# Two-layer graph network: attention weights of two source blocks in one VectorE instruction, counts laid out source block first

**Trace summary.** How to read it: one execution, slowest core, us unless ns; L and a number is a source line. 1 busy time by engine, 2 the same in 40 slices (tenths; PEclk the granted TensorE clock), 3 DMA queues, 4 the chain that set the end, 5 groups by cost and what they waited for, 6 DMA issues and landing times.

```text
span 2257.6 us, 36988 instructions
## 1 busy us (share of the span) xinstructions
PE 2085.8 (92%) x14122; PEld 1748.3 (77%) x14122; DVE 1564.8 (69%) x3175; ACT 1625.7 (72%) x3879; POOL 89.5 (4%) x90
## 2 busy tenths in 40 slices
PE   5779999999999999999999999991899999999998
PEld 4568888878888887888888888870788888888886
DVE  7689989999989989989989989884122222222222
ACT  3468888879888788889779789887555555555553
POOL 5111000010001001000000000000000000000000
PEclk9869999999999999999999999995899999999998
DMA  6022112112112112112112112105243344334441
GB/s 177 11 100 96 51 63 89 61 61 89 50 63 98 44 70 96 46 67 91 43 70 91 44 68 91 43 10 209 84 144 133 133 146 154 133 133 141 150 142 46
DMA packets 64514, 204.96 MB, mean 91 GB/s; under 512 B 11341, under 2 KB 50587, under 8 KB 51787
## 3 DMA queue, kind: packets, MB, share of 16 engines
q1 hardware_dynamic: 59851, 195.88, 23.6%
q0 software_dynamic: 2800, 5.33, 0.9%
q10 hardware_dynamic: 1680, 1.31, 0.4%
HBM read 110.99 MB, written 91.51 MB: 90 GB/s over the span
## 4 chain that ended last, share of the span: by engine, by line
PE 62%; DVE 32%; DMA 2%; issue 2%; ACT 2%; DVEq 0%; SPq 0%; ACTq 0%
PE ps_a L1828 24%; DVE tl L1372 8%; PE ps_q L1753 7%; DVE ohl L1357 7%; DVE tl L1378 7%; PE ps_a L1753 7%; PE ps_k L1753 6%; PE ps_m L1753 6%; DVE ohk L1360 6%; PE ps_o L1791 4%; PE ps_h L1763 1%; PE ps_t L1743 1%; DMA f_in<-x1d 1%; PE ps_t L1783 1%; PE ps_o L1743 1%
## 5 line engine op out<-in xcount | busy, mean ns | idle before, releaser
L1828 PE MATMUL ps_a<-halves,tur 128*128 128x512 f32 x2401 | 579.9, 398 | 57.2 <-ACT tur L1634 57.2
L1828 PEld LDWEIGHTS ps_a<-halves,tur 128*128 128x128 f32 x2401 | 449.3, 189 | 150.6 <-issue 57.6
L1571 ACT ACTIVATE tl<-tl,q 128x384 f32<-128x384 f32 (+1 forms) x833 | 501.3, 602 | 83.6 <-DVE tl L1372 81.3
L1372 DVE SCALAR_TENSOR_TENSOR tl<-K,q,K 128x384 f32<-128x384 f32 (+1 forms) x833 | 497.2, 597 | 88.0 <-PE ps_a L1753 25.1
L1378 DVE SCALAR_TENSOR_TENSOR tl<-tl,Cr 128x384 f32<-128x384 f32 (+1 forms) x833 | 446.3, 536 | 1.8 <-ACT tl L1571 1.2
L1580 ACT ACTIVATE djunk<-Cr 128x384 bf16<-128x384 bf16 (+1 forms) x833 | 424.7, 510 | 0.1
L1753 PE MATMUL ps_q<-hv,tl 128*128 128x257 f32 x1274 | 390.2, 393 | 17.6 <-DVE tl L1378 14.7
L1753 PE MATMUL ps_m<-hv,tl 128*128 128x257 f32 x1176 | 363.4, 391 | 12.4 <-DVE tl L1378 9.7
L1753 PE MATMUL ps_k<-hv,tl 128*128 128x257 f32 x1176 | 361.7, 389 | 13.2 <-DVE tl L1378 11.2
L1753 PE MATMUL ps_a<-hv,tl 128*128 128x257 f32 x1176 | 362.2, 390 | 10.5 <-DVE tl L1378 7.9
L1416 DVE TENSOR_TENSOR usum<-ps_a,ulo 128x256 f32<-128x256 f32 x49 | 20.8, 425 | 477.1 <-ACT ulo L1645 477.1
(11 more groups left out here) (172 smaller groups left out, 1626.2 us busy)
## 6 DMA issues: line engine op xcount, KB each, us to landing
countd<-Cr SPq DMA_DIRECT2D x49, 1568.0 KB, 5.4
ctb<-countd SPq DMA_DIRECT2D x49, 1568.0 KB, 6.8
x1d<-dx SPq DMA_DIRECT2D x49, 128.0 KB, 1.8
f_in<-x1d SPq DMA_DIRECT2D x7, 896.0 KB, 5.3
ux<-x1d SPq DMA_DIRECT2D x49, 128.0 KB, 2.2
dx<-in_x SPq DMA_DIRECT2D x48, 128.0 KB, 2.1
out<-uy SPq DMA_DIRECT2D x48, 128.0 KB, 1.7
xa<-in_x SPq DMA_DIRECT2D x2, 1536.0 KB, 19.2
```

Source lines behind the costliest of these rows:

```text
L1372: V.scalar_tensor_tensor(out=tl[:, t % NT, 0:n * W], in0=K1[c % 2][:, 0:n * W], scalar=q8[:, u:u + 1], in1=K2[c % 2][:, 0:n * W], op0=ALU. ...
L1571: A.activation(tl[:, t % NT, 0:n], tl[:, t % NT, 0:n], ACT.Exp, bias=q2[:, u:u + 1]) \
L1828: last = TE.matmul(ps_a[b % 2][:, 0:2 * D], tur[j][:, v, :], halves[:, u, :], start=(u == 0), stop=(u == NK - 1))
```

**Starting point.**

- median of 3 runs: 2255.2 us (2254.1 to 2257.92)
- the profiled execution, its own time: 2259.45 us
- its span in the profile: 2257.6 us
- PE (TensorE) busy: 2085.8 us, 92%
- DVE (VectorE) busy: 1564.8 us, 69%
- ACT (ScalarE) busy: 1625.7 us, 72%
- 600 to 900 us (300 us of the first layer): PE, DVE, ACT busy: 287.97, 279.84, 253.27 us
- the same stretch: granted clock, DMA share: 0.99, 0.19
- chain that ended last: PE, DVE, DMA: 62%, 32%, 2%

**Task.**

```python
# x: (6250, 256) f32; src, dst: (200000,) int32, sorted by dst
h = jnp.maximum(_layernorm(x, axis=-1), 0.0)
x = x + _L0_gnn_ref(h, Wv, bv, wq, bq, wk, bk, src, dst)     # first layer: attention
h = jnp.maximum(_layernorm(x, axis=-1), 0.0)
x = x + _L1_gnn_ref(h, W1, W2, b, src, dst)                  # second layer

def _L0_gnn_ref(x, Wv, bv, wq, bq, wk, bk, src, dst):
    h = x @ Wv + bv
    q = h @ wq + bq
    k = h @ wk + bk
    e = q[src] + k[dst]
    c = jnp.where(e > 0, e, 0.2 * e)
    m = jax.ops.segment_max(c, dst, num_segments=n)
    ex = jnp.exp(c - m[dst])
    s = jax.ops.segment_sum(ex, dst, num_segments=n)
    return jax.ops.segment_sum(h[src] * (ex / s[dst])[:, None], dst, num_segments=n)
```

**Patch.**

`weights` now handles two source blocks in one instruction: 768 columns for an even `u` and the odd one behind it, issued at the step of the odd one (block 48 of each group goes alone). For that the two slots must be neighbours, so each group takes 50 places of the ring instead of 49 (`PL`, `place_of`), and a slot's last reader is worked out anew in `exponents`. Exponents, Exp and sums stay one source block at a time, but `sums` waits for the pair. `Cr` is laid out with the source block first and the six destination slots inside it; every access to it is rewritten, and the store of the counts of one destination block now reads 49 pieces of 256 bytes in each partition where it read one run of 12,544 bytes. The second layer's first loads, whose buffers lie where `Cr` lay, also wait for the last of `degrees`.

```diff
--- before.py
+++ after.py
@@ -16,6 +16,8 @@
 LV = 32
 NT = 8
 LA = 4
+NP = -(-NK // 2)
+PL = 2 * NP
 BG = 16
 BB = GK // BG
 BANK_G = 4
@@ -235,7 +237,7 @@
         l1_from = lay[0]
 
         hv, hv_at, _ = place("hv", [W, NK, D + 2])
-        Cr, cr_at, _ = place("Cr", [W, 2 * CB, NK, W], bf16)
+        Cr, cr_at, _ = place("Cr", [W, NK, 2 * CB, W], bf16)
         tl, tl_at, _ = place("tl", [W, NT, CB * W])
         ohl = [put(f"ohl{h}", [W, BG // 2, W, 2], bf16) for h in range(2)]
         ohk = [put(f"ohk{h}", [W, BG // 2, KW, 2], bf16) for h in range(2)]
@@ -1079,6 +1081,12 @@
         def tile_no(c, u):
             return NK * c + u
 
+        def place_of(c, u):
+            return (PL * c + u) % NT
+
+        def pair_no(c, u):
+            return NP * c + u // 2 + 1
+
         def made_by(c, u, i):
             return NK * CB * c + len(chunk(c)) * u + i + 1
 
@@ -1122,7 +1130,7 @@
 
             def store_counts(b):
                 sp.wait_ge(Z["cb_read"], BANKS * (b + 1))
-                sp.dma_start(countd[b].rearrange("p (u s) -> p u s", s=W), Cr[:, b % (2 * CB), :, :]) \
+                sp.dma_start(countd[b].rearrange("p (u s) -> p u s", s=W), Cr[:, :, b % (2 * CB), :]) \
                     .then_inc(Z[f"ct_out{b % (2 * CB)}"], 16)
 
             def load_counts(b):
@@ -1155,6 +1163,7 @@
                     sp.wait_ge(Z[f"dxo{n}"], 16 * len(range(n, NK, 3)))
                 for n in range(2 * CB):
                     sp.wait_ge(Z[f"ct_out{n}"], 16 * len(range(n, NK, 2 * CB)))
+                sp.wait_ge(Z["deg_made_d"], NK * NCH)
                 for n in range(NK // FB):
                     if n >= 2:
                         sp.wait_ge(Z["c_made"], n - 1)
@@ -1361,21 +1370,22 @@
                                 keyv[:, 1, g0:g0 + BG].rearrange("p (g a) -> p g a", a=2).unsqueeze(2)
                                 .to_broadcast([W, BG // 2, KW, 2]), ALU.is_equal).then_inc(Z["oh_full"], 1)
 
-            def tile3(c, u):
-                n = len(chunk(c))
-                return tl[:, tile_no(c, u) % NT, 0:n * W].rearrange("p (b d) -> p b d", d=W)
-
             def exponents(c, u):
-                t, n = tile_no(c, u), len(chunk(c))
-                if t >= NT:
-                    dve.wait_ge(Z["w_used"], made_by((t - NT) // NK, (t - NT) % NK, len(chunk((t - NT) // NK)) - 1))
-                V.scalar_tensor_tensor(out=tl[:, t % NT, 0:n * W], in0=K1[c % 2][:, 0:n * W], scalar=q8[:, u:u + 1],
+                n, v = len(chunk(c)), u - NT
+                if v >= 0:
+                    dve.wait_ge(Z["w_used"], made_by(c, v, n - 1))
+                elif c:
+                    dve.wait_ge(Z["w_used"], made_by(c - 1, v + PL if v + PL < NK else v + PL - NT, len(chunk(c - 1)) - 1))
+                V.scalar_tensor_tensor(out=tl[:, place_of(c, u), 0:n * W], in0=K1[c % 2][:, 0:n * W], scalar=q8[:, u:u + 1],
                                        in1=K2[c % 2][:, 0:n * W], op0=ALU.add, op1=ALU.max).then_inc(Z["p_made"], 1)
 
             def weights(c, u):
-                n, s0 = len(chunk(c)), slots_of(c)
-                dve.wait_ge(Z["e_made"], tile_no(c, u) + 1)
-                V.scalar_tensor_tensor(out=tile3(c, u), in0=tile3(c, u), scalar=1e30, in1=Cr[:, s0:s0 + n, u, :],
+                n, s0, p0 = len(chunk(c)), slots_of(c), place_of(c, u)
+                v = min(u + 2, NK)
+                dve.wait_ge(Z["e_made"], tile_no(c, v - 1) + 1)
+                two = tl[:, p0:p0 + v - u, 0:n * W]
+                V.scalar_tensor_tensor(out=two, in0=two, scalar=1e30,
+                                       in1=Cr[:, u:v, s0:s0 + n, :].rearrange("p u b d -> p u (b d)"),
                                        op0=ALU.min, op1=ALU.mult).then_inc(Z["w_made"], 1)
 
             def maxima(c):
@@ -1462,7 +1472,8 @@
                             exponents(c, u + LA)
                         elif more:
                             exponents(c + 1, u + LA - NK)
-                        weights(c, u)
+                        if u % 2 or u + 1 == NK:
+                            weights(c, u - u % 2)
                         if u == FINISH_AT and c:
                             finish(c - 1)
                         if c and u in (FINISH_AT + 2, FINISH_AT + 4, FINISH_AT + 6):
@@ -1557,18 +1568,19 @@
                 b, r = m // BANKS, m % BANKS
                 act.wait_ge(Z["cb_full"], m + 1)
                 if r == 0 and b >= 2 * CB:
-                    act.wait_ge(Z["w_made"], NK * (b // CB - 1))
+                    act.wait_ge(Z["w_made"], NP * (b // CB - 1))
                     act.wait_ge(Z[f"ct_out{b % (2 * CB)}"], 16 * (b // (2 * CB)))
                     act.wait_ge(Z["deg_made_d"], NK * (b // CB - 1))
                 d0 = GD * BANK_G * r
-                A.activation(Cr[:, b % (2 * CB), :, d0:d0 + GD * BANK_G].rearrange("p h (g a) -> p h g a", a=GD),
+                A.activation(Cr[:, :, b % (2 * CB), d0:d0 + GD * BANK_G].rearrange("p h (g a) -> p h g a", a=GD),
                              cb[m % 2][:, 0:BANK_G * KW].rearrange("p (g h a) -> p h g a", g=BANK_G, a=GD), ACT.Copy) \
                     .then_inc(Z["cb_read"], 1)
 
             def exps(c, u):
                 t, n = tile_no(c, u), len(chunk(c)) * W
                 act.wait_ge(Z["p_made"], t + 1)
-                A.activation(tl[:, t % NT, 0:n], tl[:, t % NT, 0:n], ACT.Exp, bias=q2[:, u:u + 1]) \
+                at = tl[:, place_of(c, u), 0:n]
+                A.activation(at, at, ACT.Exp, bias=q2[:, u:u + 1]) \
                     .then_inc(Z["e_made"], 1)
 
             def degrees(c, u):
@@ -1577,7 +1589,7 @@
                     act.wait_ge(Z["cb_read"], BANKS * (chunk(c)[-1] + 1))
                 if tile_no(c, u):
                     act.wait_ge(Z["deg_made_d"], tile_no(c, u))
-                A.activation(djunk[:, 0:n, :], Cr[:, s0:s0 + n, u, :], ACT.Copy, accum_out=deg_p[:, u, c:c + 1]) \
+                A.activation(djunk[:, 0:n, :], Cr[:, u, s0:s0 + n, :], ACT.Copy, accum_out=deg_p[:, u, c:c + 1]) \
                     .then_inc(Z["deg_made_d"], 1)
 
             def key_rows(c):
@@ -1745,12 +1757,12 @@
                     last.then_inc(Z["cb_full"], 1)
 
             def sums(c, u):
-                t = tile_no(c, u)
-                pe.wait_ge(Z["w_made"], t + 1)
+                p = place_of(c, u)
+                pe.wait_ge(Z["w_made"], pair_no(c, u))
                 for i, b in enumerate(chunk(c)):
                     if u == 0 and b >= 4:
                         pe.wait_ge(Z["x1_made"], b - 3)
-                    TE.matmul(acc[b % 4][:, 0:D + 1], tl[:, t % NT, i * W:(i + 1) * W], hv[:, u, 0:D + 1],
+                    TE.matmul(acc[b % 4][:, 0:D + 1], tl[:, p, i * W:(i + 1) * W], hv[:, u, 0:D + 1],
                               start=(u == 0), stop=(u == NK - 1)).then_inc(Z["w_used"], 1)
 
             def levels(b, u0, u1):
@@ -1760,7 +1772,7 @@
                     if b >= CB:
                         pe.wait_ge(Z["kr_made"], 2 * (b // CB))
                 for u in range(u0, u1):
-                    last = TE.matmul(mx[:, at:at + LV], Cr[:, sl, u, :], steps[:, u, :], start=(u == 0), stop=(u == NK - 1))
+                    last = TE.matmul(mx[:, at:at + LV], Cr[:, u, sl, :], steps[:, u, :], start=(u == 0), stop=(u == NK - 1))
                 if u1 == NK:
                     last.then_inc(Z["n_made"], 1)
```

**Effect.** The edit cost 5.4% of the run time.

The change made the kernel slower by 5.5%: 2379.97 us (median of 4 runs, 2376.15 to 2381.99) against 2256.56 us of the kernel before on the same chips, a ratio of 1.0545 with a 95% interval of 1.0526 to 1.0565. That is 123 us. The prediction had the direction right, but its 2268 us and its range up to 2294 us were far too low.

What follows compares the result with a forecast made beforehand. VectorE and TensorE were taken to share the limit in each full group. Added terms of 1.85 us a group against 0.85 saved gave 1.0 us a group, some 15 us: 2268 us, range 2241 to 2294.

Steps and rivals of the forecast that it cites:

- the ring, one block shallower: Ring of 50 places a group: in effect one block shallower, said to cost nothing more in most groups.
- the late pair: Where TensorE runs dry, weights come one exponents pass plus the wider pass later: 0.53 + 0.4 = 0.9 us a group.
- The saved fixed cost: VectorE's weights: about 0.065 us saved per pair, some 13 pairs a group, 0.85 us, 14 us over 16 groups.
- Exponents ahead of `finish`: Group end: exponents of step 6 stand between TensorE's last sum and the first read of its banks, 0.53 us.
- The weights of step 2: Group start: these weights come after `finish` and no longer before it, about 0.4 us more on the path.
- The stores in small pieces: Stores of counts, 5.4 us each, get 49 times as many pieces; three pass in a group of over 80 us, expected hidden.

**Why the direction was right and the size wrong.**

**The main cause.** The kernel lost 123 us because the weights of the even block are issued one step later, and are given to TensorE only with the odd one's. The kernel before with only its scheduling changed in this way, and with instructions of 384 columns and the old layout kept, took 2381.2 us, ratio 1.0559, against 1.0545 for the full change. In steps: the late issue 63 us, the sums held until both are done 32 us, the ring of 50 places 18 us, the last two on each other 14 us. The changed kernel with the pair issued at the even step instead took 2261.8 us, ratio 1.0024, so with the even block on time all the rest of the change, the ring of 50 included, costs 5 us.

**Which step failed.** The prediction counted one place a group where TensorE runs dry and must wait about 0.9 us longer for a pair, and said that the ring, one block shallower, should cost nothing more. With that it came to 1.0 us a group, where 7.7 us were measured: the late pair cost 63 and 32 us in the steps above and not 0.9 us a group, some 14 us, and the ring 18 and 14 us more and not nothing. The direction was no luck, as the late pair was among the terms and proved to be the largest. (Its sum is also slightly off in itself: 1.0 us over 16 groups on 2255.2 us gives 2271 us and not 2268.) In the group that ends at 709 us in the changed kernel, the trace shows ten places where TensorE stood idle until weights came, 0.27 to 1.93 us each and 7.1 us together, and every other full group but the first and the last has ten or eleven. Most groups of the kernel before had four, 2.0 us together, and four of the groups a fifth of 1.85 us, so "one place" wasn't true even of that trace. Three of the ten:

```profile
626.40 0.70 PE L1765 MATMUL ps_a<-hv,tl 128*128 128x257 f32 x2 [1.40 <-DVE tl L1387]
630.67 0.70 PE L1765 MATMUL ps_a<-hv,tl 128*128 128x257 f32 x2 [0.60 <-DVE tl L1387]
...
665.72 0.70 PE L1765 MATMUL ps_a<-hv,tl 128*128 128x257 f32 x2 [0.72 <-DVE tl L1387]
```

The estimate treated VectorE's list and TensorE's list as two chains that meet once. They form a loop: VectorE's exponents wait for TensorE to free slots, its one-hots wait for TensorE's products of two rounds earlier, which stand behind sums in TensorE's list, and these sums wait for weights. The account that fits these rows is that in such a loop the two engines run free only by as many blocks as are published ahead, and that the late pair takes one of them away, 1.30 us of sums, where VectorE has just been released. No run varies that number by itself. Waits of VectorE's one-hots on TensorE, none in the waits of the kernel before from 600 to 900 us, became 13.3 us there (us in total, times, longest):

```profile
DVE ohl L1366 <- PE ps_o L1755: 13.3, 14, 1.6
```

**The saved fixed cost: right in size, worth nothing.** A pair was forecast to save 0.065 us and 14 us over the groups. In the chain the wide pass takes 0.87 us where two passes took 2 x 0.47, so 0.07 us are saved. But the kernel with all of the scheduling and two narrow passes took 2381.2 us, as fast as the one with the wide pass. The two traces show a gain and a loss that cancel. With the wide pass TensorE stood idle until weights came for 10 us less (127.4 us over the four banks against 137.5). And it ran at a lower granted clock: between 240 and 1500 us, 1 minus the granted clock, times 5 us, added over windows of 5 us, is 3.4 us in the kernel before, 10.3 us with the two late narrow passes, and 23.8 us in the full change, 14 us more. The mean clock of the runs agrees, 0.963 to 0.966 in the four with the wide pass and 0.969 to 0.970 in the four with narrow ones. Why the clock fell more often with the wide pass isn't shown. That VectorE pays a fixed cost per instruction, which one larger instruction pays once, is what the Trainium skill says (VectorE: DVE Perf Modes, on the TRN2 errata), and here 0.20 us for 128 columns against 0.47 for 384, and 0.87 for 768, agree.

**Exponents ahead of `finish`: right.** The forecast was that with 50 places a group the exponents of step 6 stand between TensorE's last sum and the reading of its banks. The changed kernel's timeline shows it, exponents at 618.36 and `v_den` behind them:

```profile
617.62 0.60 PE L1765 MATMUL ps_m<-hv,tl 128*128 128x257 f32 x2
...
618.36 0.61 DVE L1379 SCALAR_TENSOR_TENSOR tl<-K,q,K 128x384 f32<-128x384 f32 x1
618.89 0.15 DVE L1411 TENSOR_SCALAR v_den<-ps_q 128x1 f32<-128x1 f32 x1
```

TensorE's last sum ended at 618.22, so these exponents did not wait for it; they stand there because they are issued first. That term, 0.53 us, is about 8.5 us over 16 groups. The weights of step 2 come behind `finish` too, as was forecast (the pair 2, 3 starts at 621.12 us); what this costs by itself was not measured. But the ring of 50 cost 18 us where it was added to late narrow passes, and 14 us more once pairs were also released together. The end of a group shows where: the exponents from step 45 on, which are those of the next group, now wait for one block more, and the pair behind them then comes too late (chain of waits):

```profile
608.81 0.45 PE ps_m L1765 x2
...
609.36 0.62 DVE tl L1379
609.98 0.88 DVE tl L1387
...
610.90 0.70 PE ps_q L1765 x2
```

TensorE has one block of sums left, 1.30 us, and the two passes take 1.50.

**The stores in small pieces: right.** They were expected to be hidden. With the layout alone the kernel took 2257.6 us, ratio 1.0003 (0.9993 to 1.0012), though a store now lands after 9.2 us and not 5.4. The Trainium skill (DMA: Bandwidth & Descriptors, Specifications) asks for at least 512 bytes a transfer for the full rate; the slower landing of the stores in 256-byte pieces agrees. Three stores of 9.2 us in a group of 84 us leave enough room.

**What stays open.** How the 63 us of the late issue divide between the one-hots and the exponents that now stand ahead of the even block is known only in part: moving the one-hots off the even steps in the full change brought back 32 us of 123. How much of the lost clock is on the path wasn't isolated. Nor is it known where the kernel with the early pair gains back what it loses at the end of each group.

**What to carry to other kernels.**

Joining two instructions of an in-order engine is also a decision on when the first result is released and where the joined instruction stands in the list. Join towards the earlier place if its inputs are there (here Exp ran four blocks ahead, and the early pair took back 118 of 123 us). Even so it brought nothing: at 2261.8 us it is 0.24% above the kernel without any joined instruction. Where two engines wait for each other through slots and products, count the published blocks at each release, not one crossing a round; 0.07 us saved on a pass is small against a block of 1.30 us taken out of the queue.

**What the hardware showed beyond that.**

Waits of TensorE of about 2 us can cost twice. After the idle 1.93 us at 648.45 the granted clock fell from full speed to half, the 1.2 GHz level (windows: us, busy us of the engines, then granted clock, DMA share, GB/s):

```profile
645.00:648.00 3.00, 1.52 (x14) 1.14 (x12) 3.00 (x4) 3.00 (x10) 0.00 (x0) 1.00 0.42 92
648.00:650.00 2.00, 1.55 (x5) 1.35 (x6) 2.00 (x4) 0.30 (x1) 0.00 (x0) 0.79 0.99 218
650.00:652.00 2.00, 2.00 (x24) 1.63 (x23) 0.83 (x2) 0.91 (x3) 0.00 (x0) 0.50 0.99 218
652.00:654.00 2.00, 2.00 (x22) 1.61 (x22) 2.00 (x3) 1.15 (x4) 0.00 (x0) 0.85 0.99 217
```

A product of the sums took 0.86 us in the chain then, where it takes 0.43. Each such fall gives away about 1.7 us. The kernel before had 2 of them between 240 and 1500 us and the changed one 14, some 20 us of clock more. In the changed kernel they came behind ten of the fourteen waits of 1.93 us and behind all four of 2.24 us in that stretch; in the kernel before behind two of the four waits of about 1.85 us. And even at full clock a restart shows in the chain as 0.70 us for the first product where a following one takes 0.43, 0.27 us for each time TensorE runs dry.
